# Graph convolutions: every 97th tile fetched row by row by SP alone, in place of every 49th by SP and ScalarE

### Which function is being tuned?

```python
def _gcn_layer(x, row, col, ew, W, b, n):
    deg = jax.ops.segment_sum(ew, col, num_segments=n)
    dis = jnp.where(deg > 0, jax.lax.rsqrt(jnp.maximum(deg, 1e-12)), 0.0)
    norm = dis[row] * ew * dis[col]
    h = x @ W
    msg = h[row] * norm[:, None]
    out = jax.ops.segment_sum(msg, col, num_segments=n)
    return out + b
...
h = _gcn_layer(x, row, col, ew, W1, b1, n)
h = jax.nn.relu(h)
out = _gcn_layer(h, row, col, ew, W2, b2, n)
```

### Which lines change?

A lone tile follows every 96 gathered tiles in place of every 48. SP issues all its 128 rows, and ScalarE issues none. One semaphore in place of two tells GpSimd that a lone tile is there. The number of lone tiles goes from 782 // 49 = 15 to 782 // 97 = 8, and the number of gather groups, ceil((782 - lone) / 8), from 96 to 97.

```diff
-RUN = 48
+RUN = 96
 SPAN = RUN + 1
 LONE = ET // SPAN
 LONE_SLOTS = 12
-SP_ROWS, ROW_REGS = 64, 16
+ROW_REGS = 16
 RTILE_GROUPS = -(-(ET - LONE) // CG)
 LONE_EVERY = RUN // CG
...
                             there = CRING // LONE_EVERY * i + (g - 2 - LONE_EVERY + 1) // LONE_EVERY + 1
-                            pool.wait_ge(sp_tile_in, there)
-                            pool.wait_ge(act_tile_in, there)
+                            pool.wait_ge(lone_in, there)
...
                         if n >= LONE_SLOTS:
                             sp.wait_ge(summed, ((n - LONE_SLOTS) * SPAN + RUN + USED - 1) // CG + 1)
-                        for p in range(SP_ROWS):
+                        lone = CSLOTS + n % LONE_SLOTS
+                        for p in range(P):
                             if p % ROW_REGS == 0:
-                                numbers(sp, regs, n, p, min(p + ROW_REGS, SP_ROWS))
-                            fetch(sp, regs, n, p, sp_row_in)
-                        sp.wait_ge(sp_row_in, 16 * SP_ROWS * (n + 1))
-                        sp.sem_inc(sp_tile_in, 1)
+                                sp.reg_load(regs, lone_src[0:1, n * P + p:n * P + p + ROW_REGS])
+                            row = sp.snap(regs[p % ROW_REGS], min_val=0, max_val=NP - 1)
+                            sp.dma_start(conv_ring[p:p + 1, lone * D:(lone + 1) * D], table[bass.ds(row, 1), :]).then_inc(row_in, 16)
+                        sp.wait_ge(row_in, 16 * P * (n + 1))
+                        sp.sem_inc(lone_in, 1)
...
-                    def quarter(m):
-                        n, at = m // LONE_EVERY, m % LONE_EVERY
-                        if at == 0 and n:
-                            act.wait_ge(act_row_in, 16 * ACT_ROWS * n)
-                            act.sem_inc(act_tile_in, 1)
-                        if n < LONE:
-                            first, end = SP_ROWS + at * per_step, min(SP_ROWS + (at + 1) * per_step, P)
-                            for p in range(first, end):
-                                if p == first or p % ROW_REGS == 0:
-                                    numbers(act, regs, n, p, min(end, p // ROW_REGS * ROW_REGS + ROW_REGS))
-                                fetch(act, regs, n, p, act_row_in)
...
-                    act.wait_ge(table_out, 16 * NB)
-                    AHEAD = LONE_EVERY + 2
-                    for m in range(AHEAD):
-                        quarter(m)
...
                         place_steps(k + RING, k + RING).then_inc(placed, 1)
-                        if k + AHEAD <= LONE * LONE_EVERY:
-                            quarter(k + AHEAD)
```

More of the change, by code:

```diff
@@ L2345, in window @@
                 return pair[k % 2] if isinstance(k, int) and k >= two_from else pair[g % 3]
[L2347 to L2356, removed]
+            placed, tiles_landed, hot_made, summed, added, cleared, row_in, lone_in = (
+                sem(f"{name}_{n}") for n in ("placed", "landed", "hot", "sum", "acc", "cleared", "row_in", "lone_in"))
             with nc.Block() as block:
@@ L2371, in step @@
                                 if RTILE_GROUPS - 2 == LONE * LONE_EVERY - 1:
-                                    pool.wait_ge(sp_tile_in, LONE)
-                                    pool.wait_ge(act_tile_in, LONE)
+                                    pool.wait_ge(lone_in, LONE)
                                 count_landed(pool, k - 1, tiles_landed)
@@ L2392, in _ @@
                 def _(sp):
-                    regs = [sp.alloc_register(f"{name}_sp_row{u}") for u in range(ROW_REGS)]
+                    regs = [sp.alloc_register(f"{name}_row{u}") for u in range(ROW_REGS)]
                     sp.wait_ge(table_out, 16 * NB)
@@ L2414, in place_steps @@
                         return s_.copy(ew_now[:, at], ew[:, bass.ds(k * CG, CG)])
-                    regs = [act.alloc_register(f"{name}_act_row{u}") for u in range(ROW_REGS)]
-                    ACT_ROWS = P - SP_ROWS
-                    per_step = -(-ACT_ROWS // LONE_EVERY)
-                    def quarter(m):
-                        n, at = m // LONE_EVERY, m % LONE_EVERY
-                        if at == 0 and n:
-                            act.wait_ge(act_row_in, 16 * ACT_ROWS * n)
-                            act.sem_inc(act_tile_in, 1)
-                        if n < LONE:
-                            first, end = SP_ROWS + at * per_step, min(SP_ROWS + (at + 1) * per_step, P)
-                            for p in range(first, end):
-                                if p == first or p % ROW_REGS == 0:
-                                    numbers(act, regs, n, p, min(end, p // ROW_REGS * ROW_REGS + ROW_REGS))
-                                fetch(act, regs, n, p, act_row_in)
                     tiles_placed = place_lag(0) + 1
```

### What does the profiler show before the change?

The page is one execution under the profiler, slowest core; times in us unless marked ns, Lnnn a source line. Parts: engine busy times, 40 slices in busy tenths (PEclk is TensorE's granted clock), DMA queues, the critical chain, the costliest instruction groups (busy, mean ns, idle before and its releaser), DMA issues. The chain is left out here.

```text
span 5512.4 us, 93020 instructions
## 1 busy us (share of the span) xinstructions
PE 3142.7 (57%) x16921; PEld 2725.7 (49%) x16922; DVE 3262.2 (59%) x11447; ACT 1495.3 (27%) x5631; POOL 3863.1 (70%) x4021
## 2 busy tenths in 40 slices
PE   5444444356666666678899898544444454444443
PEld 3333333345555555567778777333334343333333
DVE  6887777576787878754444444544444454444446
ACT  3334333345555555452222221300000010000001
POOL 4777777635777777637777776377777757777775
PEclk7555555567878888775555555755666575555555
DMA  5222222314444444312222221122222122222222
GB/s 126 56 55 55 53 53 56 46 49 127 130 131 132 132 131 130 108 43 54 53 54 56 56 53 37 50 55 54 55 54 53 53 65 55 55 55 54 53 53 66
DMA packets 230992, 386.49 MB, mean 70 GB/s; under 512 B 88843, under 2 KB 131688, under 8 KB 230652
## 3 DMA queue, kind: packets, MB, share of 16 engines
q0 software_dynamic: 141920, 294.25, 21.1%
q1 hardware_dynamic: 80252, 84.05, 5.0%
q10 hardware_dynamic: 8480, 4.66, 0.3%
HBM read 356.11 MB, written 26.56 MB: 69 GB/s over the span
## 5 line engine op out<-in xcount | busy, mean ns | idle before, releaser
L2375 POOL DMA_INDIRECT arena<-table_gcn,idx_now x1536 | 1459.7, 950 | 605.9 <-issue 418.5
L2475 PE MATMUL pair<-arena,hotf 128*128 x3328 | 747.7, 416 | 1096.8 <-POOLq L1949 1029.5
L2475 PEld LDWEIGHTS pair<-arena,hotf 128*128 128x128 f32 x3328 | 697.3, 317 | 1139.9 <-issue 1139.8
L2496 DVE TENSOR_SCALAR hotf<-iota,rel_now,ew_now 128x128 f32<-128x128 f32 x1664 | 443.7, 362 | 955.7 <-PE pair L2478 880.1
L743 POOL DMA_INDIRECT arena<-table_attention,idx_now x816 | 801.7, 983 | 265.0 <-issue 206.5
L743 POOL DMA_INDIRECT arena<-table_key_value,idx_now x832 | 788.4, 948 | 276.1 <-issue 220.8
L1984 POOL DMA_INDIRECT arena<-table_edge_mlp,idx_now x784 | 755.6, 964 | 261.5 <-issue 213.3
L1200 PE MATMUL pair<-wide,hotf 128*128 128x130 f32 x1664 | 428.8, 437 | 642.8 <-ACT wide L1166 642.8
L1200 PEld LDWEIGHTS pair<-wide,hotf 128*128 128x128 f32 x1664 | 367.0, 324 | 707.1 <-ACT wide L1166 707.1
L2409 ACT COPY idx_now<-src_t 128x8 int32<-128x8 int32 x192 | 35.9, 197 | 1571.2 <-PE pair L2478 1230.7
L1536 PE MATMUL pair<-wide,hotf 128*128 128x132 f32 x1664 | 316.6, 349 | 232.2 <-DVE acc L1566 232.1
(11 more groups left out here) (379 smaller groups left out, 5666.7 us busy)
## 6 DMA issues: line engine op xcount, KB each, us to landing
arena<-table_gcn SPq DMA_DIRECT2D x1920, 0.5 KB
arena<-table_gcn ACTq DMA_DIRECT2D x1920, 0.5 KB
key<-rel_dram SPq DMA_DIRECT2D x104, 256.0 KB, 3.5
arena<-rel_dram SPq DMA_DIRECT2D x52, 512.0 KB
arena<-table_gcn,idx_now POOLq DMA_INDIRECT x1536
arena<-table_key_value,idx_now POOLq DMA_INDIRECT x832
arena<-table_attention,idx_now POOLq DMA_INDIRECT x816
arena<-table_edge_mlp,idx_now POOLq DMA_INDIRECT x784
```

The source lines that it names most:

```text
L2375: q_.indirect_dma_start(conv_ring[:, slot * D:(slot + 1) * D], None, table, bass.IndirectOffsetOnAxis(ap=idx_now[:, slot:slot + 1].bitcast ...
L2475: t_.matmul(sums[:, bass.ds(offset * D, D)], hot8[:, g % 2, u, :], conv_ring[:, bass.ds(slot * D, D)], start=False, stop=False)
L2496: last = v.tensor_scalar(out=hot8[:, g % 2, u, :], in0=iota[:, :], scalar1=rel_now[:, at], scalar2=ew_now[:, at], op0=ALU.is_equal, op1=AL ...
```

### How fast was the old version?

| what | value |
|---|---|
| time, median of 3 (lowest to highest) | 5509.82 us (5505.74 to 5510.28) |
| profiled execution: its time, its span | 5514.23 us, 5512.4 us |
| busy in the whole span | PE 57%, DVE 59%, ACT 27%, POOL 70% |
| gathers of the convolutions (L2375) | 1536, 1459.7 us busy, mean 950 ns |
| row fetches of the convolutions | SP 1920, ScalarE 1920 |
| busy from 5000 to 5100 us | PE 42.47, DVE 45.63, ACT 4.24, POOL 75.74 us |

### What did the forecast say?

GpSimd was taken to bound both convolutions; +20.0 us for more gathers less 7 us from shorter tails gave +13 us, 5522 us, range 5513 to 5531.

### Did it help?

The kernel needs nearly the same time, 0.26% more.

The changed kernel took 5524.0 us (median of 16 runs, 5515.47 to 5536.54), the kernel before 5511.76 us in the same comparison (16 runs, 5501.23 to 5520.48). The ratio is 1.0026, 95% interval 1.0018 to 1.0034: slower by 12 us. 5522 us was forecast, and +13 us. The interval is clear of 1, but its lower end lies just under 1.002, so the runs don't settle whether the change costs more than 0.2%.

The account below looks back on a forecast made before the run.

Parts of the forecast that it names:

- Eight more gathers of 1.25 us, +20.0 us: On GpSimd in each convolution, 776 gathers instead of 768: 8 x 1.25 = 10.0 us more, twice, +20.0 us.
- SP alone keeps up, because a tile is wanted only every 120 us: SP's row fetches: 67 us for a whole tile, asked for only every 96 gathers, 120 us, so SP holds nobody up.
- ScalarE's fetches were off the path, at most 1 us: ScalarE's row fetches were off the path; taking them away returns at most 1 us of contention.
- An earlier release of the last but one step group gives back 3.2 us at the end and 3 to 4 us between the convolutions: Tails behind the last gathers: group 102 released 7.2 us before the last gather; -3.2 us second convolution, 3 to 4 first.
- The way to "not slower": Both convolutions: tails save 5 us or more, gathers slightly faster; +8 us, 5518 us; within 0.2%, chance 0.35.

### Why was the prediction right?

The forecast was +13 us: +20 us for gathers that return to GpSimd, less 7 us for shorter tails. Measured were +12.2 us.

The main cause: GpSimd issues 776 gathers in place of 768 in each of the two convolutions, and it is the bound of both. The shorter tails behind the last gathers then take 7.8 us off. Traced from first to last gather, the convolutions took 972.87 and 972.33 us where they had taken 962.90 and 962.82, together +19.5 us. With 8 unread gathers put near the front of each convolution of the kernel before, and nothing else changed, they took 972.90 and 974.15 us, and the whole 5538.35 us against 5512.73 in that comparison.

**Eight more gathers of 1.25 us, +20.0 us.** Right: +19.5 us. The distance between the starts of two gathers is 0.94 us of busy time and 0.30 us between, and GpSimd waits for nobody else inside a convolution. A gather therefore costs its full distance wherever it stands in the stage; those put near the front cost as much, the first of them at 3548.37 us, 8 us behind the start of TensorE's first 16 matmuls. The count moves in steps of 8, since gathers come in whole groups: 7 tiles went back to GpSimd and it issued 8 gathers more.

The Trainium skill, page "Perfetto Trace Analysis", section DMA Optimizations, says that where the making of descriptors is the bottleneck, spreading DMAs over the engines that can issue them (SP, ScalarE and GpSimd) may help. The trace agrees, from the other side: with GpSimd issuing back to back, the DMA engines were busy for 0.21 of the stretch from 3600 to 4000 us, the change took rows back from SP and ScalarE, and each group of 8 gathers that returned to GpSimd cost about 10 us.

**SP alone keeps up, because a tile is wanted only every 120 us.** Right: SP needed 65.5 us for a tile (1024 rows in 524.26 us), and GpSimd never waited for it. The margin is in the spacing and not in SP: with SP alone and a row-fetched tile after every 48 gathers, wanted every 60 us, GpSimd stood 4.4 to 5.9 us at 13 of the 15 in each convolution and the kernel took 5653.78 us.

**ScalarE's fetches were off the path, at most 1 us.** Held as far as the runs resolve it. With the wider spacing but the rows still shared by both engines, the two convolutions took 973.15 and 973.92 us from first to last gather, 0.3 and 1.6 us more than with SP alone. Kernels with the same 776 gathers scatter over 972.3 to 975.5 us in the traces, so a difference of 2 us is no finding. The whole-kernel times resolve less: with the rows shared the median of five executions was 20.5 us above the kernel before, against 12.2 us with SP alone, and the intervals overlap. A gain of some us from freeing ScalarE, ahead of or outside the gathers, is therefore neither shown nor excluded, and the bound of 1 us came from no row. The kernel before made ScalarE stand 54 us at the start of each convolution, until it had issued 86 rows; that wait went away, and no part of the time in the two traces shows it.

**An earlier release of the last but one step group gives back 3.2 us at the end and 3 to 4 us between the convolutions.** Right at the end, a little small between. Before, step groups 102 and 103 both needed the last gather group. With seven fewer row-fetched tiles ahead of it, the last tile of 102 lies in the last but one gather group. The end came 27.83 us behind the start of the last gather in place of 31.00, -3.17 us; between the convolutions it was 30.33 us in place of 35.00, -4.67 us. At the end VectorE limits the gain: it now works 101, 102 and 103 in a row, its sums at 5493.65, 5502.63 and 5509.62. The forecast put the last of these sums 12.7 us behind the last gather, and it came at 12.75. (The 8.9 us that it took for VectorE's way from one sum to the next stands in no row as such: the rows of before give 12.13 us less 3.41 idle, 8.7 us. Measured were 8.98.) Holding group 102 in the changed kernel until the last gather group had landed brought the tails back to 35.59 and 31.45 us and the time to 5534.51 us, so this one release is the cause.

The first tail was under-sized because its path is another one, and the forecast had read rows of the second alone. The last gather and the last step groups of the first convolution, kernel before and changed kernel:

```profile
4476.00 2.35 PE L2475 MATMUL pair<-arena,hotf 128*128 x16 [2.66 <-POOLq L1942]
...
4483.58 0.94 POOL L2375 DMA_INDIRECT arena<-table_gcn,idx_now  x1 [0.30 <-issue]
...
4487.66 3.28 PE L2475 MATMUL pair<-arena,hotf 128*128 x16 [3.80 <-POOLq L1942]
...
4500.08 1.22 DVE L2506 TENSOR_TENSOR acc<-acc,pair 128x1024 f32 x1 [4.58 <-PE pair L2478]
```

```profile
4486.75 2.23 PE L2445 MATMUL pair<-arena,hotf 128*128 x16 [1.33 <-POOLq L1942]
...
4489.26 1.22 DVE L2476 TENSOR_TENSOR acc<-acc,pair 128x1024 f32 x1 [1.98 <-PE pair L2448]
...
4494.21 0.94 POOL L2365 DMA_INDIRECT arena<-table_gcn,idx_now  x1 [0.30 <-issue]
...
4494.98 2.24 PE L2445 MATMUL pair<-arena,hotf 128*128 x16 [0.59 <-issue]
...
4497.50 1.22 DVE L2476 TENSOR_TENSOR acc<-acc,pair 128x1024 f32 x1 [1.24 <-PE pair L2448]
...
4503.83 2.23 PE L2445 MATMUL pair<-arena,hotf 128*128 x16 [0.89 <-issue]
...
4506.35 1.22 DVE L2476 TENSOR_TENSOR acc<-acc,pair 128x1024 f32 x1 [4.57 <-PE pair L2448]
```

The last sum starts 12.14 us behind the last gather; in the kernel before it was 16.50 us. In the changed kernel each of the three sums waits for TensorE, and TensorE starts 102 and 103 without a wait that the trace shows, 0.59 and 0.89 us behind its own previous instruction. By these rows TensorE's own work, steps and finished nodes, sets the pace here rather than VectorE's. The first sum comes 2.5 us behind the release, where the forecast took 4.0 from the second convolution; the 16 matmuls of 101 took 2.23 us at a granted clock of 1.00 (2.4 GHz) in the first and 3.76 us at 0.50 (1.2 GHz) in the second. The distances between the sums are 8.24 and 8.85 us here, against 8.98 and 6.99 us in the second. So 4.36 of the 4.67 us lie between the last gather and the last sum, and 0.31 us behind it.

**The sum.** +19.5 - 3.2 - 4.7 + 0.7 us ahead of the convolutions = +12.3 us between the traced spans; +12.2 us between the medians. That the two agree to 0.1 us is partly luck: the part ahead of the convolutions alone scattered by 17 us over the traces. The gathers came out 0.5 us under the forecast and the tails 0.8 us larger. The forecast of 5522 us started from 5510 us, the median of three executions; over 16 the kernel before took 5511.76 us.

Three edited kernels with the same 776 gathers, five executions each, came out 2, 6 and 8 us above what their gathers and tails were expected to add. Each interval holds the expected figure or ends next to it, and the cause of that excess stays open.

The way to "not slower", with tails that save 5 us or more each and gathers that follow one another faster, asked for a faster gather, and its median distance stayed at 1.25 us in every kernel traced.

### What carries over to other kernels?

Where one engine issues back to back through a whole stage, a change is priced by counting what it issues, in the group size in which it issues, times the distance between two starts; how busy the helping engines are doesn't enter until one of them falls behind its own period. Then ask which consumers stand behind the last group: moving items between groups shifts who waits for the last landing, and here that gave 8 of 20 us back. A helper's period has to be compared with the spacing at which its product is asked for (65.5 us against 120 or against 60), since the same code is free at one and the bound at the other.

### What did the runs show of the hardware?

- One row of 512 bytes took 0.512 us on SP, its waits for landings included, when SP fetched alone (1024 rows in 524.26 us, 1920 in 982.71) and 0.525 us beside ScalarE's fetches (915 rows in 480.65 us). Whether ScalarE's fetches cause the difference isn't shown: SP also waits for its rows to land after every 64 of them there, and after every 128 when alone.
- Row fetches from two DMA queues in place of one did not slow the indirect gathers measurably: from 3600 to 4000 us, 319 gathers started with fetches by both engines, and 319 with SP's alone.
- The 16 matmuls of step group 101 (128x128) took 3.76 us at a granted clock of 0.50 in the second convolution and 2.23 us at 1.00 in the first.
- Work that no edit touched scattered by more than the effect: the first gather of the first convolution started between 3511.12 and 3527.81 us in the six traces. Within the two convolutions the parts agreed within a few microseconds, which is what made an effect of 0.26% legible.
